# First edge loop of a graph kernel: mask columns and exponential weights kept in a PSUM bank

### What is the reference?

```python
def _L0_gnn_ref(X, edge_index, Wq, Wk, Wv, W0, ...):
    src, dst = edge_index[0], edge_index[1]
    q = (X @ Wq).reshape(N, H, DH); k = ...; v = ...
    scores = jnp.einsum('ehd,ehd->eh', q[dst], k[src]) / jnp.sqrt(jnp.float32(DH))
    m = jax.ops.segment_max(scores, dst, num_segments=N)
    ex = jnp.exp(scores - m[dst])
    denom = jax.ops.segment_sum(ex, dst, num_segments=N)
    alpha = ex / (denom[dst] + 1e-09)
    agg = jax.ops.segment_sum(alpha[:, :, None] * v[src], dst, num_segments=N)
    ...
x = _layernorm(x + _L0_gnn_ref(x, ...), axis=-1)
x = _layernorm(x + _L1_gnn_ref(x, ...), axis=-1)
return x
```

### What was edited?

Two pieces of PSUM bank 4, of which the first 256 columns already hold the transposed chunk ends, get a new use. The row of column numbers is copied into one of them once, ahead of the loop, and `masks` reads it there. In each pass ScalarE takes the exponentials twice: into a packed array in the bank, and, as before, into the last column of each head's contribution in SBUF. `weighted` reads the packed array in PSUM in place of the SBUF column. ScalarE waits for the transposes of the pass into that bank ahead of its write, and VectorE's wait for the exponentials stands ahead of `across` in place of ahead of `weighted`.

```diff
+        columns, weights = bank(4)[:, 2 * P:3 * P], bank(4)[:, 3 * P:3 * P + HW]
...
+            minus1 = counter(act, "act_minus1", BASE)
...
                 if b_ is not None:
+                    if a_ is not None:
+                        act.wait_ge(l_lr, minus1)
                     act.wait_ge(l_d, minus2)
+                    a.activation(weights.rearrange("p (g h) -> p g h", g=G), dif.rearrange("p (h g) -> p g h", h=H), ACT.Exp)
                     a.activation(contrib_s[:, u, :, :, DH], dif.rearrange("p (h g) -> p g h", h=H), ACT.Exp)
                     a.activation(v3(fac, RING)[0:1, (r + 2) % RING, :], dcar[0:1, :], ACT.Exp).then_inc(l_e, 1)
...
+            dve.wait_ge(s_ca, acts(TILES - 1))
+            v.tensor_copy(columns, iota_row[:, :])
...
             def masks(u):
                 dve.wait_ge(l_dcr, minus2)
-                tt(hot_s[:, u, :, :], iota_row[:, None, :].to_broadcast([P, G, P]), dcr_s[:, u, :, None].to_broadcast([P, G, P]),
+                tt(hot_s[:, u, :, :], columns[:, None, :].to_broadcast([P, G, P]), dcr_s[:, u, :, None].to_broadcast([P, G, P]),
                    ALU.is_equal).then_inc(l_hot, 1)

             def weighted(u, r):
-                dve.wait_ge(l_e, minus2)
                 for s0, s1, done in ((0, PVA, l_pva), (PVA, G, l_pvb)):
                     tt(contrib_s[:, u, s0:s1, :, 0:DH], kv_s[:, r, s0:s1, D:2 * D].rearrange("p g (h w) -> p g h w", h=H),
-                       contrib_s[:, u, s0:s1, :, DH:AW].to_broadcast([P, s1 - s0, H, DH]), ALU.mult).then_inc(done, 1)
+                       weights.rearrange("p (g h) -> p g h", g=G)[:, s0:s1, :, None].to_broadcast([P, s1 - s0, H, DH]), ALU.mult).then_inc(done, 1)
...
                 if new is not None:
                     scores(r, 1)
+                if b_ is not None:
+                    dve.wait_ge(l_e, minus2)
                 if a_ is not None:
                     across((r + 3) % RING)
```

More of the change, by code:

```diff
@@ L805, in act_edges @@
                     lane_masks(new + 2, u, (r + 2) % RING)
-                for c in (minus2, minus3, minus4):
+                for c in (minus1, minus2, minus3, minus4):
                     act.reg_add(c, c, 1)
```

### What does the profiler show before the change?

One profiled execution on the slowest core, in us unless ns is written; L12 is line 12 of the kernel. 1 busy time (PEld: TensorE's weight loads), 2 busy tenths in 40 slices (PEclk: granted clock), 3 DMA queues, 4 the chain that ended last, 5 costly groups with the idle time before them and its releaser, 6 DMA issues.

```text
span 3256.4 us, 32274 instructions
## 1 busy us (share of the span) xinstructions
PE 1474.3 (45%) x7344; PEld 1144.3 (35%) x7345; DVE 1390.4 (43%) x3210; ACT 729.3 (22%) x1446; POOL 1602.8 (49%) x1609
## 2 busy tenths in 40 slices
PE   3313433433433433333346764545554555455545
PEld 1213333333333333333335542333333333333333
DVE  2115544544544555555564551333443333334333
ACT  1123222222222222222224541111111111111111
POOL 1063544544544544544523115566666665666664
PEclk9656766666666766666668885667766666667667
DMA  3362333333333333333320112122121121121111
GB/s 119 95 217 85 110 105 102 109 103 102 109 102 102 118 97 102 114 97 103 108 83 8 31 31 50 44 51 51 48 50 49 49 54 47 50 51 48 48 49 42
DMA packets 171865, 255.08 MB, mean 78 GB/s; under 512 B 74245, under 2 KB 125725, under 8 KB 171698
## 3 DMA queue, kind: packets, MB, share of 16 engines
q0 software_dynamic: 62720, 154.24, 16.9%
q1 hardware_dynamic: 104692, 98.28, 9.9%
q10 hardware_dynamic: 4418, 2.18, 0.3%
HBM read 233.05 MB, written 27.91 MB: 80 GB/s over the span
## 4 chain that ended last, share of the span: by engine, by line
another core or an unknown queue 37%; DVE 29%; issue 14%; PE 6%; DVEq 3%; ACT 3%; DMA 3%; SPq 2%; ACTq 2%; POOL 0%; POOLq 0%
DVE arena L1338 4%; DVE arena L1393 3%; DVE arena L1387 3%; DVE arena L1514 3%; DVE arena L1528 2%; DVE arena L1517 2%; PE ps L1157 1%; DMA q_tab<-arena 1%; DVE arena L1340 1%; PE ps L1144 1%; ACT arena L831 1%; PE ps L1109 1%; DVEq L1551 1%; DVE arena L1518 1%
## 5 line engine op out<-in xcount | busy, mean ns | idle before, releaser
L622 POOL DMA_INDIRECT arena<-kv_tab,arena x784 | 751.1, 958 | 901.4 <-DVE arena L1393 511.1
L667 POOL DMA_INDIRECT arena<-y_tab,arena x784 | 798.1, 1018 | 475.7 <-issue 455.4
L1157 PE MATMUL ps<-arena 128*128 128x128 f32 x1568 | 317.1, 333 | 422.8 <-issue 394.3
L1157 PEld LDWEIGHTS ps<-arena 128*128 128x128 f32 x1568 | 289.3, 244 | 563.9 <-issue 516.5
L1528 DVE TENSOR_TENSOR arena<-ps,arena 128x512 f32<-128x512 f32 x224 | 129.5, 616 | 604.3 <-remote 561.2
L1048 PE MATMUL ps<-arena 128*128 128x136 f32 x1568 | 312.2, 384 | 152.6 <-DVE arena L1393 152.6
L1048 PEld LDWEIGHTS ps<-arena 128*128 128x128 f32 x1568 | 302.6, 288 | 179.6 <-issue 179.6
L898 ACT ACTIVATE arena<-arena 128x512 f32<-128x512 f32 x224 | 120.5, 570 | 1024.9 <-DVE arena L1528 875.4
L1032 PE MATMUL ps<-ident,arena 8*128 8x8 f32 x56 | 13.4, 240 | 686.5 <-DVE arena L1358 610.8
L1356 DVE COPY arena<-arena 8x1 f32<-8x1 f32 x56 | 7.9, 141 | 667.5 <-remote 665.5
L1144 PE MATMUL ps<-w1blk,eaT 113*128 x456 | 273.5, 683 | 42.2 <-issue 39.6
(11 more groups left out here) (209 smaller groups left out, 2057.6 us busy)
## 6 DMA issues: line engine op xcount, KB each, us to landing
arena<-d SPq DMA_DIRECT2D x59, 897.0 KB
arena<-kv_tab,arena POOLq DMA_INDIRECT x784
arena<-y_tab,arena POOLq DMA_INDIRECT x784
eat<-ea SPq DMA_DIRECT2D x59, 112.0 KB
kv_tab<-arena SPq DMA_DIRECT2D x10, 625.0 KB
ea<-in_edge_attr_dram SPq DMA_DIRECT2D x2, 3125.0 KB
y_tab<-arena SPq DMA_DIRECT2D x20, 312.5 KB
arena<-q_tab SPq DMA_DIRECT2D x59, 64.0 KB
```

Source lines behind the costliest of these rows:

```text
L622: g.indirect_dma_start(kv_s[:, r, t, :], None, kv_tab, bass.IndirectOffsetOnAxis(ap=v3(idx, RING)[:, r, t:t + 1], axis=0)).then_inc(l_g[r] ...
L667: g.indirect_dma_start(yg_s[:, r, t, :], None, y_tab, bass.IndirectOffsetOnAxis(ap=v3(idx1, 2)[:, u, t:t + 1], axis=0)).then_inc(m_g[r][k] ...
L1157: last = mm(bank(6 + u)[:, 0:W], yg_s[:, r, t, :], hot1_s[:, u, t, :], start=(t == 0), stop=(t == G - 1))
```

### How fast was the old version?

| | |
|---|---|
| median of 3 executions | 3268.28 us (3261.64 to 3274.62) |
| the profiled execution | 3258.73 us, span 3256.4 us |
| busy share of the span | PE 45%, PEld 35%, VectorE (DVE) 43%, ScalarE (ACT) 22%, GpSimd (POOL) 49% |
| granted TensorE clock, mean | 0.681 |
| chain that ended last, by engine | unknown queue 37%, DVE 29%, issue 14%, PE 6%, ACT 3% |

### Faster or slower?

New time over old: 1.0111, so slower.

The changed kernel takes 3305.07 us (median of 10, 3299.53 to 3312.10) against 3269.88 us for the kernel before (median of 10): ratio 1.0111, interval 1.0096 to 1.0126, 35 us slower. The profiled execution took 3306.09 us, its span is 3303.8 us.

A forecast was written before the change was run, and what follows sets the result against it. The prediction took the alternation of GpSimd's gathers with VectorE's copy, averages, masks and weighted values to bound the loop; three operations, 17 ns each in 56 passes, gave 0 to 3 us off 3268 us: 3267 us, range 3249 to 3285 us.

The forecast's parts named there:

- PSUM reads would be no dearer: VectorE's three changed operations per pass: 542 ns with one PSUM operand against 559 ns all-SBUF, under 3 us over 56 passes.
- a turn of gathers, copy, masks, weighted values and gathers: Loop: GpSimd and VectorE take turns, the copy idling 13.37 us and GpSimd 10.39 us; nothing of the 13.4 us should go.
- neither can show: ScalarE's second exponential, some 0.4 us a pass, and VectorE's earlier wait: both hidden, except in the last passes.
- one for GpSimd, not for data: Copy at the head of `across`: its 13.37 us of idling is a wait until GpSimd's last of 14 gathers is over.
- dearer broadcast reads of PSUM: Three VectorE operations, each 0.1 us dearer: 17 us over 56 passes, 3285 us; slower by over 0.5% had chance 0.13.

### Why was the prediction wrong?

The main cause of the 35 us: the change makes ScalarE wait for TensorE's transposes of the chunk ends before it writes the exponentials into their PSUM bank, and VectorE wait for the exponentials before it reads that bank. The transposes' count comes only at the end of the 13 us stall that paces the loop. So the exponentials, which were over 12.8 us before the stall ended, now start when it ends, and each full turn of the loop (from one start of VectorE's copy at the head of `across` to the next) is longer by the 0.80 us from their start to the copy: 27.63 us before, 28.43 us after (medians), 44 of the 50 turns counted being over 27 us. 44 times 0.80 us is 35 us. These two waits alone, put into the kernel before with no second exponential and nothing in PSUM, cost 0.8% (ratio 1.0080, 1.0063 to 1.0097); without ScalarE's wait, with the packed weights in SBUF, the rest of the change cost 0.3% (1.0030, 1.0015 to 1.0044), against 1.2% (1.0116) for the whole change on the same chip. As far as the runs show, the price comes from the two waits together: VectorE's early wait without ScalarE's is within that 0.3%. ScalarE's without VectorE's early one was not run; in the kernel before the weighted values, ahead of which VectorE's wait stood, start 4.8 us after the copy (940.73 against 935.92 us), so an estimate from these times is that 0.8 us of exponentials would have stayed hidden there.

Point by point:

- That PSUM reads would be no dearer was right: weighted values took 1067 ns after and 1073 before, masks 2005 and 2006 ns.
- That the loop is a turn of gathers, copy, masks, weighted values and gathers was right; GpSimd waits for the weighted values in both kernels (511.1 us before, 560.7 us after). What ties the copy to the gathers is another thing than the prediction said, as follows.
- The step that failed: "the moved wait stands earlier, but the exponentials were over at 923.07 us, 12.8 us ahead of the copy [...]; neither can show". This took the exponentials' old start as given, though the diff puts a new wait in front of them. I had described that wait and never asked when its count arrives. It arrives at the end of the stall, so the start moved by some 13 us, and a chain of 0.80 us that I had booked at zero was paid in nearly every turn.
- Under it lay a wrong reading: that the copy's wait was "one for GpSimd, not for data". With the copy put ahead of its waits it ran without idling, amid a gather (0.13 us at 742.87, in a gather from 742.66 to 743.61), and the 13.24 us stood ahead of the next operation, behind the waits. What was late is the count of TensorE's transposes (935.90 us in the kernel before, for a copy that started at 935.92). The evidence that I took for GpSimd (no wait after the last gather) fits the count as well. Had I read it so, ScalarE's new wait for the same count would have been the price to look for.
- The way to be slower that the prediction named, dearer broadcast reads of PSUM with 3285 us, did not happen; another one did.

The Trainium skill, "SBUF — State Buffer", section "SBUF: two separate sides", says that VectorE's operations in a two-port mode, fp32 copies within SBUF among them, and GpSimd's operations exclude one another through a shared pair of ports, each for a whole instruction. By that rule, if it takes in a copy of one number on each partition, the copy would stand until the gather in hand ends; here the trace does not show that, since the copy took 0.13 us in mid-gather.

That the two waits are there at all is no whim. The Trainium skill, "PSUM — Partial Sum Buffer", section "PSUM bank collisions raise a hardware error", wants engines that use PSUM to be ordered by bank and quadrant of partitions, or more simply by bank, and not by address. No run here shows a collision.

### What carries over to other kernels?

A wait that is added for safety has the price of the moment at which its count arrives: look up in the trace when that count really comes, not when its producer's row ends. Before work is put into a shared PSUM bank, list the waits that the sharing brings; work that was hidden in a stall is paid in full once its start hangs on what ends the stall and the operation that paces the loop waits for it. And where a row says "remote", name every semaphore of the wait before choosing a cause: moving the instruction ahead of its waits tells a held instruction from a late count.

### What did the runs show of the hardware?

TensorE's count can come long after its rows. In one mid-loop pass of the changed kernel the transposes' row ends at 914.90 us (914.63 + 0.27), and the trace's log of that semaphore has the update at 928.39 us; in a pass of the kernel before it is 935.90 us, after a row that ends at 922.27. The transposes are not the first to be late. TensorE's query matmuls stand ahead of them in its order; by the same log two of their counts come at 925.51 and 928.35 us in that pass of the changed kernel, though the rows of those matmuls end by 914.68 us (912.96 + 1.72). The count of the sums by destination, which stand ahead of the queries, comes at 914.18 us, after rows that end at 913.13. So the delay begins with the query matmuls, and the transposes' count follows the second of the two by 0.04 us. After the loop's last gather the copy stands still no longer, and the transposes' count comes 0.01 us after their row (1721.48 and 1721.47 us in the changed kernel). While gathers run, the wait ends 2.6 to 2.9 us after the last gather in most turns, and earlier in about every ninth, where the copy can start amid the gathers (900.52 us in the changed kernel). Why these counts are late is open: with the broadcast load of the destination line cut from 897 to 8 KB a pass the copy still waited 11.2 us on average, and the gathers themselves were not changed. The Trainium skill, "Perfetto Trace Analysis", section "Tensor Engine Instruction (MATMUL, LD_WEIGHTS)", says that the end shown for a TensorE row is an estimate and that the count follows it once PSUM has the data; the trace agrees with the order, and here the distance was 13.5 us.
